# Grouped attention: adding the residual X with an identity matmul and copying it back with ScalarE

### Which function is being tuned?

```python
def _L1_attn_ref(x, w_qkvw, w_out):
    ...
    qkvw = x @ w_qkvw
    ...
    scores = q @ k.swapaxes(-2, -1) * scale
    attn = jax.nn.softmax(scores, axis=-1)
    o = (attn @ v).swapaxes(1, 2).reshape(B, S, dim)
    return o * w.reshape(B, S, dim) @ w_out
...
x = x + _L1_attn_ref(_layernorm(x, axis=-1), L1_attn_w_qkvw, L1_attn_w_out)
x = x + _L1_ffn_ref(_layernorm(x, axis=-1), ...)
```

### What was edited?

For each group TensorE first writes X of that group into banks 4 and 5 by a matmul with the identity, and the 16 matmuls of the projection accumulate on it. ScalarE copies the banks to X. The copy stands in ScalarE's order behind the exponential of step 2; for the last group it stands between slots 1 and 2 of the fourth block, which is where VectorE has its step for the last group too.

```diff
                 pe.wait_ge(s4_oT, n + 1)
+                for half in range(2):
+                    pe.matmul(bank[4 + half][:], ident[:], XG[:, n // G4, :, half, n % G4], start=True, stop=False,
+                              skip_group_check=True)
                 for bb in range(2):
                     for r in range(4):
                         for half in range(2):
                             lanes = slice(64 * half, 64 * half + 64)
                             mm = pe.matmul(bank[4 + half][:, bb * D:(bb + 1) * D],
                                            oT4[lanes, r, bb].rearrange("p i r -> p (i r)"), wo4[lanes, r],
-                                           start=r == 0, stop=r == 3)
+                                           start=False, stop=r == 3, skip_group_check=True)
...
+            def keep_x(n):
+
+                if not 0 <= n < GROUPS:
+                    return
+                for half in range(2):
+                    act.wait_ge(s4_y, 2 * n + (half + 1))
+                    act.copy(XG[:, n // G4, :, half, n % G4],
+                             bank[4 + half][:].rearrange("p (b d) -> p b d", b=2)).then_inc(s4_x, 1)
...
                 exp4(n, 2)
+                keep_x(n - 2)
...
-            tiles(act, 6, s5)
+            tiles(act, 6, s5, (2, lambda: s4(GROUPS + 1)))
...
-            def add4(n, half):
-
-                if not 0 <= n < GROUPS:
-                    return
-                dve.wait_ge(s4_y, 2 * n + (half + 1))
-                xs = XG[:, n // G4, :, half, n % G4]
-                dve.tensor_tensor(xs, bank[4 + half][:].rearrange("p (b d) -> p b d", b=2), xs, ALU.add).then_inc(s4_x, 1)
-
...
-                add4(n - 2, 0)
-                add4(n - 2, 1)
```

### What did one profiled run look like?

One profiled execution on the slowest core, in us unless ns is written; L12 is line 12 of the kernel. 1 busy time (PEld: TensorE's weight loads), 2 busy tenths in 40 slices (PEclk: granted clock), 3 DMA queues, 4 the chain that ended last, 5 costly groups with the idle time before them and its releaser, 6 DMA issues.

```text
span 2440.7 us, 36368 instructions
## 1 busy us (share of the span) xinstructions
PE 2313.9 (95%) x10980; PEld 1466.0 (60%) x10980; DVE 1717.7 (70%) x3195; ACT 1032.4 (42%) x2703; POOL 1573.4 (64%) x1349
## 2 busy tenths in 40 slices
PE   7999899999988999899999988999999999689998
PEld 3555466666665555466666665555655555356665
DVE  4888577777753332477777763664599999978886
ACT  5665466666651111466666651111422332222332
POOL 4775787887850112588788761222599999657774
PEclk9999899999999999899999999999999999889999
DMA  4100000000002110100000001010000000000000
GB/s 156 39 0 9 13 10 9 9 10 9 2 14 78 30 30 20 51 11 10 9 9 10 2 10 47 27 30 22 1 1 1 1 1 38 1 1 18 17 17 18
DMA packets 54923, 47.95 MB, mean 20 GB/s; under 512 B 7600, under 2 KB 52288, under 8 KB 54080
## 3 DMA queue, kind: packets, MB, share of 16 engines
q1 hardware_dynamic: 54848, 47.04, 6.1%
HBM read 23.64 MB, written 6.55 MB: 12 GB/s over the span
## 4 chain that ended last, share of the span: by engine, by line
PE 37%; issue 25%; POOL 21%; DVE 12%; DMA 2%; SPq 1%; ACT 1%; POOLq 1%; DVEq 0%; ACTq 0%
PE bank L607 11%; PE bank L617 7%; POOL arena L1672 5%; POOL arena L1690 4%; POOL arena L1684 4%; PE bank L681 4%; DVE arena L1412 3%; POOL arena L1816 3%; PE bank L456 3%; PE bank L537 2%; PE bank L488 2%; PE bank L666 1%; POOL arena L1819 1%; DMA X<-in_x 1%; PE bank L708 1%
## 5 line engine op out<-in xcount | busy, mean ns | idle before, releaser
L537 PE MATMUL bank<-arena 128*128 128x512 f32 x768 | 371.1, 608 | 9.2 <-DVE arena L1226 8.3
L1672 POOL TENSOR_TENSOR arena<-arena 128x512 f32<-128x512 f32 x256 | 266.2, 1040 | 169.4 <-DVE arena L1200 169.4
L607 PE MATMUL bank<-arena 128*128 128x512 f32 (+1 forms) x704 | 317.1, 595 | 1.0 <-DVE F L1238 1.0
L898 ACT ACTIVATE arena<-arena 128x256 f32<-128x256 f32 x512 | 256.0, 502 | 71.2 <-DVE arena L1195 69.0
L961 ACT ACTIVATE arena<-bank,arena 128x512 f32<-128x512 f32 x96 | 65.9, 686 | 412.0 <-PE bank L607 412.0
L607 PEld LDWEIGHTS bank<-arena 128*128 128x128 f32 (+1 forms) x704 | 131.6, 189 | 141.1 <-issue 135.4
L1333 DVE SCALAR_TENSOR_TENSOR arena<-bank,arena 128x512 f32<-128x512 f32 x96 | 71.5, 747 | 201.3 <-ACT arena L961 201.3
L537 PEld LDWEIGHTS bank<-arena 128*128 128x128 f32 x768 | 139.4, 195 | 115.7 <-issue 110.1
L1189 DVE TENSOR_TENSOR arena<-bank,arena 128x512 f32<-128x512 f32 x256 | 174.9, 683 | 46.1 <-PE bank L507 46.1
L1773 POOL TENSOR_TENSOR arena<-arena,F 128x2048 f32<-128x2048 f32 x47 | 191.4, 4085 | 18.6 <-ACT arena L1008 9.5
L1205 DVE COPY arena<-bank 128x512 f32<-128x512 f32 x128 | 88.4, 691 | 160.7 <-PE bank L517 160.7
(11 more groups left out here) (182 smaller groups left out, 4985.9 us busy)
## 6 DMA issues: line engine op xcount, KB each, us to landing
X<-in_x SPq DMA_DIRECT2D x8, 512.0 KB, 3.8
arena<-F SPq DMA_DIRECT2D x64, 64.0 KB
arena<-F SPq DMA_DIRECT2D x16, 256.0 KB
out<-X SPq DMA_DIRECT2D x8, 512.0 KB, 2.9
arena<-F SPq DMA_DIRECT2D x64, 63.5 KB
arena<-F SPq DMA_DIRECT2D x16, 254.0 KB
arena<-in_wqkv SPq DMA_DIRECT2D x2, 1536.0 KB, 6.7
arena<-in_w SPq DMA_DIRECT2D x2, 1386.0 KB, 6.6
```

Of the source, the lines that this page charges most:

```text
L537: mm = pe.matmul(dst, s2_hT[:, k], wqkv[:, k, lo:lo + 512], start=k == 0, stop=k == KD - 1)
L607: mm = pe.matmul(bank[b + 2 * (j % 2)][0:n, :], w1[:, k, c:c + n], s3_hT[:, k], start=k == 0, stop=k == KD - 1)
L898: i = act.activation(pr[:, p, h], pr[:, p, h], ACT.Exp, bias=nmx[:, p, h:h + 1], accum_out=sm[:, p, h:h + 1])
L1672: pool.tensor_tensor(pr[:, p], pr[:, p], rsm[:, p].unsqueeze(2).broadcast_to([P, 2, 2 * P]), ALU.mult).then_inc(s2_nm, 1)
```

### What were the times without the change?

| what | value |
|---|---|
| time, median of 3 (lowest to highest) | 2444.8 us (2443.41 to 2445.68) |
| profiled execution, its own time | 2442.69 us |
| its span | 2440.7 us |
| mean granted TensorE clock, of full speed | 0.981 |
| busy in the span: TensorE, VectorE | 2313.9 us (95%), 1717.7 us (70%) |
| busy in the span: ScalarE, GpSimd | 1032.4 us (42%), 1573.4 us (64%) |
| additions to X (L1470) | 16, of 678 ns, first at 1854.7 us, last at 2146.9 us |
| projection matmuls (L708) | 256 records, first at 1835.9 us |

### Did it help?

New time over old: 1.0023, so close to no change.

The changed kernel takes 2450.93 us (median of 10, 2448.64 to 2452.56), the kernel before 2445.15 us (median of 10, 2443.41 to 2446.43): 1.0023 times, 95% interval 1.0014 to 1.0031, 5.8 us longer. The executions of the two don't overlap.

A forecast was written before the change was run, and what follows sets the result against it. The prediction took a chain of waits through TensorE and VectorE as the bound, with both and GpSimd nearly full. Six periods (+1.5 us) and the end's terms (+1, +3.2, +1 to +1.7 us) summed to about +7 us: 2451.5 us, range 2445 to 2457 us.

The forecast's parts named there:

- What bounds it: Grouped attention from group 2 on: a chain through TensorE and VectorE parts; TensorE, VectorE and GpSimd busy over 38 of 40 us.
- A period: One 48.2 us turn of grouped attention: TensorE gains 1.8 us, VectorE loses near 1.4 us; growth about 0.4 us by the chain.
- The way to a faster kernel: Attention periods: VectorE's 1.4 us sets the period, TensorE hides its 1.8 us in waits; 2441 us; faster given 7%.
- The sum over the groups: Six periods of the grouped attention together: 0 to +2.5 us, say +1.5 us.
- the second to last group: Group 6, near the attention's end: 1.8 us of matmul and a ScalarE copy before the reciprocal replace the additions, about +1 us.
- the last pair of identity matmuls: Ahead of the last projection, after TensorE's idle stretch: the matmuls slow down like that projection, about +3.2 us.
- The handover to the next block: End of attention: ScalarE copies X and applies a norm before the copy starting the next stage's matmuls, +1 to +1.7 us.

### Why was the prediction right?

The main cause is shown: in front of each of the eight output projections TensorE does a pair of identity matmuls, 1.72 us at full clock, on the path that sets the time. With these alone (VectorE copying where it added) the kernel took 12.6 us more than before; with the second half alone (ScalarE copying, and X not added at all) it took 7.7 us less; the change made it 5.8 us longer, 2450.93 us against 2445.15 us. The forecast was 2451.5 us, slower.

What bounds it: the prediction said that the chain of each period has a part on TensorE and a part on VectorE, and that TensorE, VectorE and GpSimd have little room. That held. In a period of 48.20 us they were busy for 46.62, 46.37 and 46.95 us.

A period: it said 1.8 us more on TensorE and 1.4 us less on VectorE on one chain, so up to 0.4 us more. Measured: 1.72 us more, and 48.53 us in place of 48.20 us, +0.33 us. With the measured terms that sum is 1.72 - 1.38 = 0.34 us, where 1.38 us is from the start of the additions to the start of the reciprocal behind them, before the change:

```profile
1951.14 1.28 DVE L1470 TENSOR_TENSOR X<-bank,X 128x512 f32<-128x512 f32 x2
1952.52 1.76 DVE L1436 RECIPROCAL bank<-arena 128x256 f32<-128x256 f32 x1
```

But after the change the chain of waits no longer goes round through this part of VectorE: its second half runs through GpSimd's products, which the prediction did not have on the path, and TensorE waits for nothing but them, 0.27 us in a period, and is busy for the other 48.26 us. With ScalarE copying and no identity matmuls GpSimd was busy through the whole period of 46.89 us; the pair made it 48.53 us. The old chain with the measured terms (48.54 us), TensorE's own load (48.26 us) and the round trip through GpSimd (48.53 us) lie so close that no run tells them apart, and that the sum meets the measurement to 0.01 us may be chance. The way to a faster kernel that the prediction named, TensorE hiding its pair in its waits, was closed: TensorE had 48.20 - 46.62 = 1.58 us of idle time in a period for 1.72 us of work.

That the matmuls are paid in full shows in two kernels: with VectorE copying where it added, and so not relieved, a period is 49.92 us, 1.72 us over the kernel before; with each identity matmul done twice it is 50.24 us, 1.71 us over the changed kernel.

The sum over the groups: it said 0 to +2.5 us, say +1.5 us, for six periods, and about +1 us for the second to last group, whose reciprocal has to wait for ScalarE's copy. The starts of the reciprocal behind each group's addition or copy tell what was lost up to there. Before, it stands at 1952.52 us behind the third group (the row above); behind the sixth and the seventh:

```profile
2099.63 1.76 DVE L1436 RECIPROCAL bank<-arena 128x256 f32<-128x256 f32 x1
...
2129.10 1.76 DVE L1436 RECIPROCAL bank<-arena 128x256 f32<-128x256 f32 x1
```

After, behind the third, the sixth and the seventh:

```profile
1955.42 1.75 DVE L1449 RECIPROCAL bank<-arena 128x256 f32<-128x256 f32 x1
...
2103.52 1.75 DVE L1449 RECIPROCAL bank<-arena 128x256 f32<-128x256 f32 x1
...
2134.42 1.76 DVE L1449 RECIPROCAL bank<-arena 128x256 f32<-128x256 f32 x1 [2.13 <-ACT X L1030]
```

The trace of after is 1.9 us behind that of before already when the first changed instruction starts, so 1.9 us comes off each difference: 1.0 us is lost behind three groups, 2.0 us behind six (6 x 0.33 us) and 3.4 us behind seven. Six periods were 2.0 us, not 1.5 us. The second to last group was 1.4 us, not 1 us, and for the reason given: its reciprocal waits 2.13 us for ScalarE's copy.

The term that was mis-sized most is the last pair of identity matmuls. The prediction gave it 3.2 us, at low clock. The pair and the last projection took 8.06 us together where the projection alone took 6.30 us: +1.8 us. The pair did run at half clock, but TensorE was then busy earlier, and the clock came up within the projection. The granted clock over the pair, and over the projection behind it, in the changed kernel:

```profile
2145.34:2149.12 3.78, 3.78 (x6) 1.24 (x6) 2.53 (x9) 0.34 (x1) 1.84 (x5) 0.50 0.00 0
2149.12:2153.40 4.28, 4.28 (x34) 3.47 (x34) 0.00 (x0) 0.02 (x1) 0.93 (x2) 0.87 0.00 0
```

0.50 is 1.2 GHz, half of full clock. Before the change the projection alone had 0.59:

```profile
2140.03:2146.33 6.30, 6.30 (x33) 4.89 (x34) 2.54 (x10) 0.93 (x2) 2.76 (x6) 0.59 0.00 0
```

This is as the Trainium skill has it in "TensorE: Matmul & The Clock Gate", section "What's actually happening": "the default state is throttled, and activity releases the throttle". The trace agrees, with 0.50 after the idle stretch and 0.87 in the next 4.3 us of work.

The +1.8 us is from one trace of each kernel, and the point at which the clock comes up moved between kernels. With ScalarE copying and no identity matmuls the last projection, behind the same 1.98 us of idle time as before the change, took 5.27 us at a mean clock of 0.71 in place of 6.30 us at 0.59; with VectorE copying where it added, the last pair and the projection took 7.63 us in place of 8.06 us. So the pair cost 1.3 to 2.8 us there, depending on which traces are compared, and less than 3.2 us in each.

The handover to the next block: the prediction said +1 to +1.7 us, since ScalarE copies X and does a norm before the copy that the next block's first matmuls wait for. TensorE's wait for that copy grew from 0.46 to 1.54 us, 1.1 us. But 0.6 us came back at once: the second group of matmuls starts 5.69 us after the first in place of 6.30 us, because its turned input no longer keeps TensorE waiting for GpSimd (0.40 us before, nothing after). About +0.5 us is left. From TensorE's last turn of the attention's output (the step ahead of the last projection) to that second group it was 17.33 us before and 19.56 us after the change; with the last group alone done as before it was 17.23 us, and the kernel took 2447.46 us.

That the total came so near is partly luck. The terms were +1.5, +1, +3.2 and +1 to +1.7 us, 6.7 us or more; the traces show +2.0, +1.4, +1.8 and +0.5 us, and 0.7 us that no term had. The groups were put too low by 0.9 us and the end too high by 2 to 2.6 us, and the errors cancel in part.

The price of a pair has a second source. The Trainium skill says in "FP8 and Floating Point Precision", section "TensorE Precision Notes", that a true float32 matmul makes four passes through the array; four passes of 512 columns at 2.4 GHz would be an estimate of 0.85 us. The trace has 1.72 us for two, 0.86 us each, and agrees.

Not settled: 0.7 us of the difference between the two traces lies in the 288 us behind the handover. The length of that stretch was 287.3 us before, 288.0 us after, 287.2 us with the last group done as before, 288.0 us with VectorE copying in its old place, and 288.5 and 288.4 us with ScalarE copying and no identity matmuls or each of them twice, so no cause can be named.

### What carries over to other kernels?

Before work is moved from one engine to another, compare the two prices and ask whether both engines lie on the same chain: here 1.38 us came off VectorE and 1.72 us went onto TensorE in the same period, which grew by 0.33 us. Ask too what else is close behind: with the additions off VectorE and nothing put onto TensorE a period became 1.31 us shorter, and then GpSimd was busy all of the time. An addition of 0.68 us on VectorE is a bad trade for a float32 identity matmul of 0.86 us when TensorE is already busy for 46.6 of 48.2 us. Count the last turns of a pipelined loop by themselves: by the traces the first six groups lost 2.0 us together, the seventh alone 1.4 us, and the last projection with the handover 2.2 us.

### What was not expected of the hardware?

Extra matmuls behind an idle stretch cost less than their time at half clock: at the end of the attention the second pair added 0.9 us (8.06 to 8.9 us with the projection) and the first 1.8 us (1.3 to 2.8 us over all the kernels), against 3.78 us for a pair at 1.2 GHz. In the changed kernel the granted clock was 0.50 over the pair and 0.87 over the projection behind it, where the projection alone had 0.59. And ScalarE copies a 128 x 512 float32 bank from PSUM to SBUF in 587 ns where VectorE takes 679 ns for the same copy and 678 ns for the addition: for VectorE the second operand from SBUF is free.
